# A shared network that begins inside the tower, and one engine that combines the experts

## What was changed

- **Shared network begins inside the tower.** TensorE does `shared_up(0)` ahead of the tower's step 29 (TILES + 6) and `shared_up(1)` ahead of step 30. For this the shared products use other banks of PSUM: up into `V_ps` and `xsT_ps`, down into `xtok_ps` and `rows_bank`. Some waits are moved behind the early part.
- **Sigmoid's table earlier.** ScalarE computes a sigmoid whose result nobody reads ahead of step 29; the table load stands there with it.
- **Gatings in the table chain.** VectorE does the gating and addition of shared tiles 0 to 5 (`early(k)`) between the links of the chain. Of the seven words of experts six are read in the early part, and the seventh in the expert loop.
- **Padding in pairs.** Two addresses are packed in one word, so that SyncE reads four words instead of eight. They are now counted from the start of each expert's region, and are made after the first instruction of the chain.
- **VectorE alone combines.** GpSimd's combining is gone. VectorE combines all 23 tiles in seven groups (3, 3, 3, 3, 4, 4, 3), the first five behind shared tiles 18 to 22, and SyncE stores in the order of the tiles, each as soon as it is done. The last shared part no longer waits for the last result's copy.

```diff
-    POOL_SPANS = [(0, EARLY // 4), (EARLY // 4, EARLY // 2)]
-    DVE_SPANS = [(EARLY // 2, EARLY * 3 // 4), (EARLY * 3 // 4, EARLY), (EARLY, EARLY + 4), (EARLY + 4, EARLY + 8), (EARLY + 8, TILES)]
+    SPANS = [(n * EARLY // 4, (n + 1) * EARLY // 4) for n in range(4)] + [(EARLY, EARLY + 4), (EARLY + 4, EARLY + 8), (EARLY + 8, TILES)]
...
+        hidT_ps = (V_ps[:, :, :].rearrange("p a b -> p (a b)"), xsT_ps[:, :, :].rearrange("p a b -> p (a b)"))
+        shared_up_ps = hidT_ps
+        shared_down_ps = rows_ps
...
             sp.wait_ge(S.pads_ready, 1)
-            for e in range(E):
-                at = sp.value_load(pad_i[0:1, e:e + 1], min_val=0, max_val=E * REGION - P)
-                sp.dma_start(routed[bass.ds(at, P), :], pad_row[:]).then_inc(S.padded, 16)
+            for e in range(0, E, 2):
+                pair = sp.value_load(pad_words[0:1, e // 2:e // 2 + 1], min_val=0, max_val=PAD_RADIX ** 2 - 1)
+                for held, at in ((e, pair % PAD_RADIX), (e + 1, pair // PAD_RADIX)):
+                    region = routed[held * REGION:(held + 1) * REGION + P, :]
+                    sp.dma_start(region[bass.ds(at, P), :], pad_row[:]).then_inc(S.padded, 16)
...
-            for k0, k1 in DVE_SPANS[:2]:
-                sp.wait_ge(S.fin_ready, k1 - DVE_SPANS[0][0])
-                for k in range(k0, k1):
-                    store_tile(sp, k)
-            for k0, k1 in POOL_SPANS:
-                sp.wait_ge(S.pool_fin_ready, k1)
-                for k in range(k0, k1):
-                    store_tile(sp, k)
-            for k in range(EARLY, TILES):
-                sp.wait_ge(S.fin_ready, k + 1 - DVE_SPANS[0][0])
+            for k in range(TILES):
+                sp.wait_ge(S.fin_ready, k + 1)
                 store_tile(sp, k)
...
-            pool.wait_ge(S.prob_ready, 1)
-            pool.wait_ge(S.sadded, EARLY)
...
-                pool.tensor_tensor(y2, y2, prob[:, k0:k1, :].unsqueeze(3).to_broadcast([P, k1 - k0, 2, D]), ALU.mult).then_inc(S.pool_mid_ready, 1)
...
-            unrolled_steps(step, 2, TILES + 8)
-
-
-            for sm in (S.h_ready, S.h2_ready, S.xs_ready, S.scores_read, S.rank_read):
-                pe.wait_ge(sm, TILES)
+            unrolled_steps(step, 2, TILES + 5)
+
             pe.wait_ge(S.ffn_loaded, 16 * 7)
...
-            shared(0, EARLY)
+            for sm in (S.odd_copied, S.xsT_copied, S.xs_ready):
+                pe.wait_ge(sm, TILES)
+            shared_up(0)
+            step(0, TILES + 6)
+            shared_up(1)
+            step(0, TILES + 7)
+            step(0, TILES + 8)
+            shared(0, EARLY, begun=2)
             pe.wait_ge(S.sadded, EARLY)
+            for sm in (S.h_ready, S.h2_ready, S.scores_read, S.rank_read):
+                pe.wait_ge(sm, TILES)
...
-            pe.wait_ge(S.hid_ready, NT)
-            pe.wait_ge(S.yo_ready, NT)
+            pe.wait_ge(S.xgT_copied, NT)
             shared(EARLY, TILES)
...
-            unrolled_steps(step, 2, TILES + 7)
+            unrolled_steps(step, 2, TILES + 5)
+            act.activation(warm[:], iota8[:, 0:1], ACT.Sigmoid)
+            unrolled_steps(step, TILES + 6, TILES + 7)
...
+            def early(k):
+                shared_gate(k)
+                if k > 0:
+                    shared_add(k - 1)
...
             link(dve.tensor_tensor(cnt_f[:], base[0:1, :], region_at[0:1, :], ALU.subtract))
+            pack(pad_words, cnt_f, PAD_RADIX).then_inc(S.pads_ready, 1)
+            early(0)
...
             link(dve.tensor_reduce(ends[:], ends_m[:, :, :], AX_X, ALU.add))
+            early(1)
...
-            for k in range(EARLY):
-                shared_gate(k)
-                if k > 0:
-                    shared_add(k - 1)
-                if k > 2 and len(words) < COLS // WORD:
+            for k in range(6, EARLY):
+                early(k)
+                if len(words) < COLS // WORD:
                     words.append(load_word(dve, len(words)))
...
-                if k >= EARLY + 6 and k - EARLY - 6 < 2:
-                    span = DVE_SPANS[k - EARLY - 6]
-                    dve.wait_ge(yin_loaded[span], 16)
-                    combine(*span)
-                if k >= EARLY + 8 and k - EARLY - 8 < 2:
-                    span = DVE_SPANS[2 + k - EARLY - 8]
+                if k >= EARLY + 6:
+                    span = SPANS[k - EARLY - 6]
                     dve.wait_ge(yin_loaded[span], 16)
                     combine(*span)
             shared_add(TILES - 1)
-            dve.wait_ge(yin_loaded[DVE_SPANS[4]], 16)
-            combine(*DVE_SPANS[4])
+            for span in SPANS[TILES - EARLY - 6:]:
+                dve.wait_ge(yin_loaded[span], 16)
+                combine(*span)
```

71 lines of the change are left out of this document (34 added, 37 removed).

## The computation

```
h   = patches(x) @ W.T + b                               # 2944 x 128
u   = layernorm(h)
X_t = A-recurrence over the 92 patches of u @ B          # 4 heads of 64 (log-space scan in the reference)
h   = h + (X scaled by its largest value, times e^2) @ C + u @ D
xt  = layernorm(h)
shared = silu(xt @ sw1) * (xt @ sw3) @ sw2
scores = xt @ gate_w.T                                   # 8 experts
idx = top_k(scores + biases, 2);  p = sigmoid(top_k(scores, 2)), normed to a sum of 1
out = h + sum over the two: p * expert(xt) + shared      # expert: silu(xt@w1) * (xt@w3) @ w2
```

## The kernel as it stood

| | |
|---|---|
| median of 3 runs | 257.57 us (256.53 to 258.12) |
| the profiled execution | 257.11 us, span 255.4 us |
| TensorE busy | 215.2 us, 84% |
| VectorE busy | 177.1 us, 69% |
| ScalarE busy | 113.3 us, 44% |
| GpSimd busy | 106.6 us, 42% |
| chain that ended last | PE 77%, DVE 11%, SyncE's queue 3%, the rest 9% |
| mean granted clock of TensorE | 0.942 of full |

### Its profile

One profiled execution on the slowest core, in us unless ns is written; L12 is line 12 of the kernel. 1 busy time (PEld: TensorE's weight loads), 2 busy tenths in 40 slices (PEclk: granted clock), 3 DMA queues, 4 the chain that ended last, 5 costly groups with the idle time before them and its releaser, 6 DMA issues.

```text
span 255.4 us, 6139 instructions
## 1 busy us (share of the span) xinstructions
PE 215.2 (84%) x1809; PEld 208.6 (82%) x1809; DVE 177.1 (69%) x789; ACT 113.3 (44%) x423; POOL 106.6 (42%) x128
## 2 busy tenths in 40 slices
PE   0589999999999999655699899999999999894600
PEld 0478999999999998545698899999999999794500
DVE  1246689889889898868544677777777777249930
ACT  2023556556656565554032465555655556231100
POOL 5000005454454454567000166676666767546000
PEclk9999999999999999956799999999999999999755
DMA  3379792010101111112223123333333211086222
...
## 3 DMA queue, kind: packets, MB, share of 16 engines
...
...
## 4 chain that ended last, share of the span: by engine, by line
PE 77%; DVE 11%; SPq 3%; issue 2%; ACT 2%; DMA 1%; DVEq 0%; ACTq 0%
PE tok_ps L553 10%; PE y_ps L553 9%; PE tok_ps L481 9%; PE uT_ps L562 5%; PE n_ps L562 5%; PE V_ps L454 4%; PE V_ps L456 4%; PE y_ps L500 4%; PE tok_ps L518 4%; PE V_ps L488 3%; DVE h_all L867 3%; PE y_ps L518 2%; PE uT_ps L529 2%; PE xtok_ps L445 2%; PE V_ps L462 2%
## 5 line engine op out<-in xcount | busy, mean ns | idle before, releaser
L391 POOL DMA_INDIRECT routed<-send,slot_all x46 | 44.3, 962 | 73.0 <-ACT send L612 38.7
L396 POOL DMA_INDIRECT results<-yo,xg x53 | 52.0, 981 | 48.3 <-ACT yo L578 24.3
L849 DVE COPY w_now<-w_all 128x768 f32 x53 | 39.2, 741 | 0.0
L824 DVE TENSOR_TENSOR hid<-act_h,tok_ps 128x256 f32<-128x256 f32 x39 | 16.4, 420 | 21.3 <-ACT act_h L645 10.2
L553 PE MATMUL tok_ps<-xgT,w_now 128*128 128x128 f32 x216 | 28.7, 276 | 0.3 <-ACT xgT L578 0.3
L481 PE MATMUL tok_ps<-wT,xT 128*128 128x128 f32 x184 | 27.4, 295 | 0.8 <-ACT wT L578 0.8
L553 PE MATMUL y_ps<-xgT,w_now 128*128 128x128 f32 x208 | 27.5, 275 | 0.0
L553 PEld LDWEIGHTS tok_ps<-xgT,w_now 128*128 128x128 f32 x216 | 26.3, 192 | 0.5 <-ACT xgT L578 0.5
L578 ACT ACTIVATE XT<-V_ps 128x128 f32<-128x128 f32 x46 | 12.8, 278 | 30.5 <-PE V_ps L488 21.3
L553 PEld LDWEIGHTS y_ps<-xgT,w_now 128*128 128x128 f32 x208 | 25.3, 192 | 0.0
L824 DVE TENSOR_TENSOR hid<-act_h,y_ps 128x256 f32<-128x256 f32 x37 | 15.6, 421 | 14.0 <-ACT act_h L645 8.3
...
## 6 DMA issues: line engine op xcount, KB each, us to landing
...
results<-yo,xg POOLq DMA_INDIRECT x53, 2.3
```

The lines of the kernel that those rows point to most:

```text
L391: pool.indirect_dma_start(out=routed, out_offset=bass.IndirectOffsetOnAxis(ap=slot_all[:, k, j:j + 1], axis=0), in_=send[:, k, j, :], in_o ...
L396: pool.indirect_dma_start(out=results, out_offset=bass.IndirectOffsetOnAxis(ap=xg[:, k % XR, D:D + 1].bitcast(I32), axis=0), in_=yo[:, k % ...
L824: dve.tensor_tensor(hid[:, turn, :, :].rearrange("p q n -> p (q n)"), act_h[:, turn, :], up_ps[turn][:, 2 * P:4 * P], ALU.mult).then_inc(d ...
L849: dve.tensor_copy(w_now[:, k % 3, :], w_all[:, bass.ds(expert(k, words), 1), :].rearrange("p a h -> p (a h)")).then_inc(S.w_placed, 1)
```

## Measured

New time over old: 0.9726, so faster.

The changed kernel takes **250.50 us** (median of 4, 249.18 to 250.98) against 257.26 (4 runs, 256.53 to 258.12) beside it: a ratio of 0.9726 with a 95% interval of 0.9686 to 0.9765. The profiled execution took 250.82 us with a span of 249.1 (before 257.11 and 255.4), so it is 6.3 us shorter in the span. The page of after, in part: busy time by engine, and the shares of the chain that ended last.

A forecast was written before the change was run, and what follows sets the result against it. Bound: the early shared part's end, 79 us of rigid experts, then the final chain, where the stores' stream binds. 257.11 - 4.0 (early) - 3.4 (end) = 249.7, 250.2 by the median, stated as 250.0; range 247.9 to 253.4.

The forecast's parts named there:

- The tower's delay, 2.0 us: Tower's end: the two up-products, at half clock, make the tower end 2.0 us later; bounds 0.4 and 2.4.
- The gain in the chain: Early part: six gates and five adds inside VectorE's table chain, 3.1 us with pad packing; early part ends 4.1 sooner.
- I take it as full from 119.8 on: Early part: TensorE's clock assumed full from 119.8 us on, since work moves into the stretch that had 0.39 us.
- The alternative that the prediction priced: Early part: the second slow stretch stays, 3.4 us at half clock, 1.7 lost, so the gain is 2.4 us.
- the 4.0 on record: Early part: the forecast's net gain of 4.0 us, between 2.4 and 5.7.
- The end, 3.4 us: Combining and stores: the stores' stream, 17.5 us at 86 GB/s behind the `yin` loads, ends 3.4 us sooner.
- The 3.1 of contention: Combining: VectorE's first group beside GpSimd took 4.7 us against 1.57 alone; 3.1 us go when GpSimd leaves.
- Rival 1: Early part: the clock isn't full in the hole; 2 to 4 us at half give 252 to 254; chance 0.14.
- Rival 2: Whole early part: VectorE's chain feeds TensorE in doses, the clock stays at half; slower, 261; chance 0.03.
- Rival 3: The end gains nothing: stores still wait for the last `yin` loads or VectorE stalls on one; 253.4; chance 0.09.
- Rival 4: Tower's end: the up-products delay the tower by 0.4 us only; 248.4; chance 0.06.
- Rival 5: Table chain: gates only lengthen it, tables become the bound, gathered tiles 5 us later; 254 to 257; chance 0.06.

The follow-up runs named there:

- run 1: The changed kernel with the old end put back (GpSimd combines six tiles, old store order), so the early part alone: 252.51 us, ratio 0.9811.
- run 5: The changed kernel with the odd tiles' stores issued from ScalarE's queue, the even tiles' from SyncE's: 251.45 us, ratio 0.9768.
- run 10: The changed kernel with each group's stores in four DMAs, 32 partitions outermost, and the combining begun one shared tile sooner: 244.31 us, ratio 0.9475.
- run 4: The changed kernel with each group's tiles stored in four DMAs with 32 partitions outermost, instead of one narrow DMA per tile: 245.81 us, ratio 0.9549.
- run 8: The changed kernel with GpSimd doing elementwise operations of its former sizes, on otherwise unused data, beside VectorE's combining: 253.43 us, ratio 0.9844.
- run 2: The kernel before with the changed end alone (VectorE combines all tiles, stores in order), early part untouched: 254.92 us, ratio 0.9901.
- run 11: The changed kernel with unused TensorE products in the tower's last nine steps and five more ahead of the first shared down-product: 250.80 us, ratio 0.9752.
- run 12: The changed kernel with wide stores, combining two shared tiles sooner, unused TensorE products in five tower steps and no early sigmoid: 244.38 us, ratio 0.9473.
- run 9: The changed kernel with the six gates and five adds moved out of the table chain and put behind it again: 255.21 us, ratio 0.989.
- Run 7: The changed kernel without the early sigmoid, both table loads behind the tower's last scores: 249.68 us, ratio 0.9687.
- run 6: The changed kernel with unused TensorE products ahead of its waits in five of the tower's last steps: 248.74 us, ratio 0.9646.

## Review

### Why the prediction was right, point by point

**The time**: 250.0 was said, 250.5 measured. The sum of gains was 7.4; the medians give 6.8. That it came so near is in part luck, since two terms of the early part were off in opposite directions.

**The tower's delay, 2.0 us.** In the profiled execution it was 2.35 at the last rank product (118.12 against 115.77), of which 0.6 was there before any changed instruction: the score product of the tile before starts at 112.57, not at 111.99 as before. But in the runs 1, 5 and 10, which have the same early code, the clock fell only at 114.0 to 114.3, the first up-product ran at the full clock, and `cnt_f` stood at 117.6 to 117.7. The mean of the six executions with that code (after and the runs 1, 4, 5, 8, 10) is 118.2, that of the two without (before, run 2) 116.8: **1.4** instead of 2.0, between the bounds of 0.4 and 2.4. The premise "the clock is half before the first changed instruction" failed in half of them.

**The gain in the chain.** By the prediction's terms the way from `cnt_f` to the last early add is 6.78 + 3.1 + 7.93 = 17.8, and to the copy 18.05. With the clock full all the way it measured 17.66 (run 11) and 18.19 (run 12), so the costing of the mixed gates, with VectorE's overlap, was right. **The step that failed is "I take it as full from 119.8 on".** In the changed kernel the clock stays at half until 124.2 to 125.6, and the six executions take 19.2 to 19.4. The reason given, that TensorE had only 0.39 us of work ahead of the second fall and would now have it filled, does not hold: it was busy 3.40 of 3.40 us from 119.8 to 123.2 and the clock stayed at 0.50.

In the profiled execution the 1.3 us lost stand in the chain: from `cnt_f` to the seventh gate it takes 11.33 (118.90 to 130.23) instead of 6.78 + 3.1 = 9.88, with the three waits of 0.61, 0.73 and 0.44, and the rest takes 7.77, where 7.93 was said. The alternative that the prediction priced, 3.4 us at half, 1.7 lost and a gain of 2.4, comes close to what that execution shows (2.5), but partly by luck: from 119.8 on the clock was at half for 5.8 us, which by the same price would have lost 2.9. Half the clock cost less than half of the time, probably because at the full clock TensorE would have waited for the chain now and then (in run 12 it is busy 2.98 of the 3.40 us from 119.8).

Over all executions the errors nearly cancel: 1.4 of delay and 24.5 - 19.3 = 5.2 of gain leave **3.7** (141.24 to 137.49) against the 4.0 on record. Why the gain is there, the mixing of the gates, is shown by run 9.

**Hidden work.** The table load (1.28 at 113.28) was hidden in the profiled execution, as said: the copy of `nT` behind it still waited 0.55 us for its product. In the runs 1, 5 and 10, where the up-product ahead ran at the full clock, that cover was gone: the copy stood directly behind the sigmoid, 0.9 behind the start of its product instead of 0.49. The prediction had priced that at up to 0.5. Run 7 shows that the sigmoid ahead of the tower's end is worth nothing, a question the prediction didn't ask. The pads took 6.70 (said 6.85), the gathers began at 130.46 (said 129.1) since the words came at 129.49 (said 128), and TensorE still had cover: the experts' stretch did not move by 0.03.

**The end, 3.4 us.** Said: loads of `yin` through, then 17.5 of stores at 86 GB/s, then 1.1. Seen: full DMA engines until about 230.5, 0.29 and 86 GB/s from there, and 230.5 + 17.5 + 1.1 = 249.1, the span. From the `yin` issue to the end the seven executions with the changed end and narrow stores from one queue, without GpSimd beside, take 28.8 to 29.8, mean 29.1, the two with the old one 32.6 and 32.0: **3.2**. That the stream is the bound is shown from both sides: a wider store gains 4.1, a second queue nothing. It also waited for the loads, as said: 1.46 of the stores' 1.51 MB moved after 231. The 3.1 of contention is real (run 8: 3.7 on the six instructions, 2.8 at the end). The prediction set it off against VectorE's six additional tiles and gave the gain to the order of the stores; by run 8 the order without GpSimd's leaving gives 0.4 to 1.0 of it. The two belong together: it is the first store, 7.62 behind the `yin` issue instead of 11.80, that starts the stream sooner. VectorE ended its sums 7.9 before the end of the span.

**The rivals.** Rival 1 (the clock) did happen in mechanism, with more than its 2 to 4 us at half (5.8 in the profiled execution) but at a cost of 1.3, so that its 252 to 254 didn't come. Rival 2 didn't: from 126.6 on the clock is full. Rival 3 is refuted by run 2. Rival 4 (the tower delayed by 0.4) is close to the runs 1, 5 and 10 in its cause, the clock full at the first up-product, but with 0.9 of delay. Rival 5 didn't: the gathers begin 1.4 us later than worked out, not 5, and the experts' stretch is as long as before.

**Open**: what decides when the clock falls. Executions of the same early code differ by 2.9 us in the fall and 1.35 in the copy. Contrary to the expectations of the runs 6 and 11, TensorE's pauses alone don't decide it: in after it was busy 2.37 of the 4 us from 108 to 112 and the clock fell at 111.9, in run 12 it was busy 1.79 of the 4 us from 114 to 118 and the clock stayed full. And in run 12 the two executions with the highest mean clock (0.990 and 0.991) took 242.33 and 244.72, so the clock alone doesn't explain the spread of the times either.
